# Packed dispatch rows, blocks read from register addresses, and expert weights loaded without gates

## The diff under test

Rows of one expert follow the rows of the one before without a gap, so `slots_x` has 2048 rows, is not filled, and the counts by blocks are no longer worked out ahead of the slots. A block is loaded as the 128 rows that start at its first row, an address that VectorE works out and SP holds in a register; one DMA brings one block (before: two), in a ring of 8 blocks (before: 12). ScalarE makes each block's column of result rows in `where`, adding a large number to rows outside the block. All experts are loaded at once; ScalarE makes five high halves ahead of the router's output, and GpSimd makes the low halves of five experts.

```diff
-    XRING = 12
+    XRING = 8
+    WIN = 2 * N - P
-    slots_x = nc.dram_tensor("slots_x", (NB * P, XW), F32, kind="Internal").ap()
+    slots_x = nc.dram_tensor("slots_x", (2 * N, XW), F32, kind="Internal").ap()
...
-            load_expert(0)
-            rows_of = slots_x.rearrange("(p a) d -> p a d", p=P)
-            sp.wait_ge(s_zero, 2)
-            for a, n in ((0, 11), (11, 10), (21, 10)):
-                sp.dma_start(rows_of[:, a:a + n, :], zeros[:, 0:n, :]).then_inc(s_fill, 16)
+            for q in range(E + 1):
+                load_expert(q)
...
-            for q in range(1, EARLY + 3):
-                load_expert(q)
...
-            for q, (gate_sem, count) in zip(range(EARLY + 3, E + 1, 2), ((s_to, 2), (s_sc[0], 8 * NT), (s_to, 3))):
-                sp.wait_ge(gate_sem, count)
-                load_expert(q)
-                load_expert(q + 1)
...
+                    regs = [sp.alloc_register(f"window{f}_{i}") for i in range(lo, min(lo + XRING, NB))]
+                    sp.load(regs, wini[0:1, lo:lo + len(regs)])
...
+                    sp.dma_start(xb[b % XRING], slots_x[bass.ds(at[b], P), :]).then_inc(s_xb[b % XRING], 16)
+                sp.wait_ge(s_win, f + 1)
+                windows(0)
                 for i in range(4):
                     sp.wait_ge(s_sc[i], 16 * NT // 2 * (f + 1))
...
+            def low_by_pool(q):
+                e = order[q]
+                pool.wait_ge(s_whi, q + 1)
+                pool.tensor_tensor(wl[:, e, :], w_raw[:, e, :], wh[:, e, :].bitcast(F32), ALU.subtract)\
+                    .then_inc(s_wlo_p, 1)
...
# ScalarE, in each block
+                        act.activation(where[:, b:b + 1], xb[b % XRING][:, D:XW], ACT.Identity,
+                                       bias=inv[:, b:b + 1]).then_inc(s_ix, 1)
# ScalarE, in the head
+                if 2 <= r <= 4:
+                    split_high(r - 2)
-            split_high(0)
+            split_high(3)
             logits_out(0, 0)
+            split_high(4)
             logits_out(0, 1)
+            for q in (5, 6):
+                split_high(q)
...
# VectorE, route
-                cnt = big[:, 0:E * NT].rearrange("p (e k) -> p e k", k=NT)
-                link(tt(cnt, bank[4][:, 0:E].unsqueeze(2).to_broadcast([P, E, NT]),
-                        kk[:, None, :].to_broadcast([P, E, NT]), ALU.is_gt))
-                link(red(nblk[:], cnt, AX.X, ALU.add))
                 before = big[:, 0:E * E].rearrange("p (e g) -> p e g", g=E)
-                link(tt(before, nblk[:, None, :].to_broadcast([P, E, E]), lt[:], ALU.mult))
+                link(tt(before, bank[4][:, None, 0:E].to_broadcast([P, E, E]), lt[:], ALU.mult))
...
# VectorE, shared expert
-                    if f == 0:
-                        for q in (i + 1,) if i < 6 else (2 * i - 5, 2 * i - 4):
-                            split_low(q)
+                    if i == 1:
+                        block_sums(f)
+                    if i == 3:
+                        block_table(f)
+                    if f == 0 and i:
+                        split_low(i + 6)
...
-            dve.memset(zeros[:, :, 0:D], 0.0).then_inc(s_zero, 1)
-            dve.memset(zeros[:, :, D:XW].bitcast(I32), NOWHERE).then_inc(s_zero, 1)
```

More of the change, by code:

```diff
@@ L42, in macaron_kernel @@
     RING = 4
-    XRING = 12
-    NQ, QRING = (NB + 1) // 2, XRING // 2
+    XRING = 8
+    WIN = 2 * N - P
     NSTK = 4
@@ L50, in macaron_kernel @@
     XW = D + 1
-    NOWHERE = 1 << 29
+    NOWHERE = float(1 << 29)
     STK = 6 * HD
@@ L84, in macaron_kernel @@
         att = xn
-        to_row = sb("to_row", [P, 4, NT], I32)
+        to_row = sb("to_row", [P, 4, NT])
+        ones_f = sb("ones_f", [P, 1])
+        part_no = sb("part_no", [P, 1])
         ident = sb("ident", [P, P])
@@ L105, in macaron_kernel @@
         lt = sb("lt", [P, E, E], BF16)
-        bno = sb("bno", [1, NB])
+        bno = sb("bno", [P, NB])
         gate = sb("gate", [P, 2, NT])
@@ L120, in macaron_kernel @@
         r1.close()
[L121 to L124, removed]
         r7 = ExitStack()
@@ L162, in macaron_kernel @@
         base = sb("base", [P, E], F32, r2)
-        bex = sb("bex", [1, NB], F32, r2)
+        cn = sb("cn", [P, E], F32, r2)
+        tab = sb("tab", [P, 3, E - 1], F32, r2)
+        sums = sb("sums", [P, 3], F32, r2)
+        diag = sb("diag", [P, 3, NB], F32, r2)
+        first = sb("first", [P, NB], F32, r2)
+        win = sb("win", [P, NB], F32, r2)
+        past = sb("past", [P, NB], F32, r2)
+        less_n = sb("less_n", [P, 1], F32, r2)
+        inv = sb("inv", [P, NB], F32, r2)
         bexi = sb("bexi", [1, NB + 1], I32, r2)
+        wini = sb("wini", [1, NB + 1], I32, r2)
+        where = sb("where", [P, NB], U32, r2)
         slot = sb("slot", [P, 2, NT], U32, r2)
@@ L198, in macaron_kernel @@
         r5.close()
-        xp += [sb(f"xp{i}", [P, 2, XW]) for i in range(2, QRING)]
+        xp += [sb(f"xp{i}", [P, 2, XW]) for i in range(2, XRING // 2)]
         xb = [xp[i // 2][:, i % 2, :] for i in range(XRING)]
@@ L209, in macaron_kernel @@
         s_wlo_v = sem("s_wlo_v")
+        s_wlo_p = sem("s_wlo_p")
         s_rw = sem("s_rw")
-        s_zero = sem("s_zero")
         s_eps = sem("s_eps")
         s_rb = sem("s_rb")
-        s_fill = sem("s_fill")
         s_dv = sem("s_dv")
@@ L233, in macaron_kernel @@
         s_slot = sem("s_slot")
+        s_cn = sem("s_cn")
+        s_sums = sem("s_sums")
+        s_tab = sem("s_tab")
         s_bex = sem("s_bex")
+        s_win = sem("s_win")
+        s_inv = sem("s_inv")
+        s_ix = sem("s_ix")
         s_sc = [sem(f"s_sc{i}") for i in range(4)]
         s_to = sem("s_to")
-        s_xb = [sem(f"s_xb{i}") for i in range(QRING)]
+        s_xb = [sem(f"s_xb{i}") for i in range(XRING)]
         s_xt = sem("s_xt")
@@ L296, in macaron_kernel @@
         order = [E] + list(range(E))
-        EARLY = 8
+        LOW_P = (2, 3, 4, 5, 6)
         NJ = NT + NB
@@ L356, in landed @@
         def landed(f, b):
-            r = b // 2 % QRING
-            return s_xb[r], 16 * (f * ((NQ - r + QRING - 1) // QRING) + b // 2 // QRING + 1)
+            r = b % XRING
+            return s_xb[r], 16 * (f * ((NB - r + XRING - 1) // XRING) + b // XRING + 1)
         def scattered(f, b):
@@ L405, in _, with windows, load @@
             sp.dma_start(rows_q[8:, :], within[:]).then_inc(s_msk, 16)
-            for q, (gate_sem, count) in zip(range(EARLY + 3, E + 1, 2), ((s_to, 2), (s_sc[0], 8 * NT), (s_to, 3))):
-                sp.wait_ge(gate_sem, count)
-                load_expert(q)
-                load_expert(q + 1)
             def blocks(f):
[L413 to L416, removed]
+                at = {}
+                def windows(lo):
+                    regs = [sp.alloc_register(f"window{f}_{i}") for i in range(lo, min(lo + XRING, NB))]
+                    sp.load(regs, wini[0:1, lo:lo + len(regs)])
+                    for i, reg in enumerate(regs):
+                        at[lo + i] = sp.snap(reg, donate=True, min_val=0, max_val=WIN)
+                def load(b):
+                    sp.dma_start(xb[b % XRING], slots_x[bass.ds(at[b], P), :]).then_inc(s_xb[b % XRING], 16)
+                sp.wait_ge(s_win, f + 1)
+                windows(0)
                 for i in range(4):
                     sp.wait_ge(s_sc[i], 16 * NT // 2 * (f + 1))
-                for q in range(QRING):
-                    load(q)
+                for b in range(XRING):
+                    load(b)
                 if f == 0:
@@ L425, in blocks @@
                     sp.dma_start(dec[:], masks[:, 0:SEQ]).then_inc(s_dcy, 16)
[L426 to L431, removed]
+                for b in range(XRING, NB):
+                    if b % XRING == 0:
+                        windows(b)
+                    sp.wait_ge(s_ix, f * NB + b - XRING + 1)
+                    load(b)
             def load_results(f):
@@ L529, in _ @@
             link(pool.tensor_copy(kk[:], iota_i[:, 0:NT]))
-            link(pool.iota(iota_i[0:1, 0:NB], pattern=[[P, NB]], base=0, channel_multiplier=0))
-            link(pool.tensor_copy(bno[:], iota_i[0:1, 0:NB]))
-            link(pool.memset(lt[:], float(P)))
+            link(pool.iota(iota_i[:, 0:NB], pattern=[[P, NB]], base=0, channel_multiplier=0))
+            link(pool.tensor_copy(bno[:], iota_i[:, 0:NB]))
+            link(pool.iota(iota_i[:, 0:1], pattern=[[0, 1]], base=0, channel_multiplier=1))
+            link(pool.tensor_copy(part_no[:], iota_i[:, 0:1]))
+            link(pool.memset(lt[:], 1.0))
             link(pool.affine_select(out=lt[:], in_=lt[:], compare_op=ALU.is_gt, fill=0.0, base=0,
@@ L537, in _ @@
                                     pattern=[[1, P]], channel_multiplier=-1))
+            link(pool.memset(ones_f[:], 1.0))
             pool.tensor_copy(ident_b[:], ident[:]).then_inc(s_const, 1)
@@ L546, in _ @@
                                pattern=[[-1, SEQ]], channel_multiplier=32).then_inc(s_place, 1)
```

(79 more changed lines are left out.)

## What the kernel has to compute

```python
x = x + 0.5 * _L0_ffn_ref(_layernorm(x), ...)      # 16 experts, top 2, plus one shared expert
x = x + _L0_attn_ref(_layernorm(x), ...)           # 16 heads of 16, causal, linear decay
x = x + 0.5 * _L0_ffn_ref(_layernorm(x), ...)      # same weights

# _L0_ffn_ref
probs = softmax(xt @ Wr.T + bias); topk_val, topk_idx = top_k(probs, 2)
w = topk_val / (sum(topk_val) + 1e-9)
y[e] = (silu(xt @ Wg[e]) * (xt @ Wu[e])) @ Wd[e]   # 256 -> 128 -> 256
routed = sum over the two chosen experts of w * y
shared = silu(xt @ sWg) * (xt @ sWu) @ sWd
return routed + shared
```

## Baseline

| | us |
|---|---|
| timed executions | 345.13, 346.90, 349.13 |
| median | 346.9 |
| span of the profiled execution | 348.3 |
| busy PE, DVE, ACT, POOL | 260.2, 245.2, 168.0, 156.8 |
| chain of waits: share of PE, DVE, DMA, POOL | 44%, 19%, 11%, 10% |

### Profiler output for the unedited kernel

How to read it: one execution, slowest core, us unless ns; L and a number is a source line. 1 busy time by engine, 2 the same in 40 slices (tenths; PEclk the granted TensorE clock), 3 DMA queues, 4 the chain that set the end, 5 groups by cost and what they waited for, 6 DMA issues and landing times.

```text
span 348.3 us, 6358 instructions
## 1 busy us (share of the span) xinstructions
PE 260.2 (75%) x1815; PEld 187.6 (54%) x1815; DVE 245.2 (70%) x800; ACT 168.0 (48%) x433; POOL 156.8 (45%) x248
## 2 busy tenths in 40 slices
PE   1827637999991788988999999988469089999900
PEld 0627525999980355544333333557257059999700
DVE  8787593788876971757899998458576018888725
ACT  3477431556553156457666677773523015655400
POOL 7207880476665003302767754310037704777620
PEclk9976865999996599998999999999859559999955
DMA  7996829155512507992533300000002261456037
GB/s 255 400 361 222 307 95 298 44 151 148 166 35 71 172 25 196 239 269 83 125 94 91 93 2 3 2 2 0 0 32 107 93 194 44 153 153 205 18 114 247
DMA packets 30472, 46.23 MB, mean 133 GB/s; under 512 B 5391, under 2 KB 23573, under 8 KB 30056
## 3 DMA queue, kind: packets, MB, share of 16 engines
q1 hardware_dynamic: 24776, 33.97, 31.5%
q0 software_dynamic: 5664, 11.87, 11.0%
HBM read 27.98 MB, written 20.61 MB: 140 GB/s over the span
## 4 chain that ended last, share of the span: by engine, by line
PE 44%; DVE 19%; DMA 11%; POOL 10%; issue 9%; ACT 4%; SPq 1%; POOLq 0%; DVEq 0%; ACTq 0%
PE bank L314 16%; PE bank L1074 6%; POOL slots_x L566 5%; PE bank L1037 5%; PE bank L1050 4%; POOL results L577 3%; PE bank L321 3%; PE bank L969 3%; DVE bank L1458 3%; DVE wl L1230 3%; DMA results<-ysb,xp 3%; DMA yg<-results 2%; DMA w_raw<-in_experts 2%; PE bank L878 2%; DVE xn L1245 2%
## 5 line engine op out<-in xcount | busy, mean ns | idle before, releaser
L577 POOL DMA_INDIRECT results<-ysb,xp x62 | 60.9, 983 | 51.5 <-issue 35.6
L1458 DVE CUSTOM_DVE_ANT_0 bank<-bank,dec 128x512 f32<-128x512 f32 (+3 forms) x128 | 60.1, 518 | 12.8 <-PE bank L1037 11.9
L842 ACT ACTIVATE ct<-bank 128x512 f32<-128x512 f32 (+1 forms) x96 | 44.7, 518 | 17.4 <-PE bank L1050 16.5
L566 POOL DMA_INDIRECT slots_x<-xn,slot x32 | 33.8, 1056 | 33.2 <-DVE slot L1307 24.2
L314 PE MATMUL bank<-wh,xT_h 128*128 x124 | 41.6, 336 | 1.5 <-DVE xT_l L1357 1.5
L722 ACT ACTIVATE xT_h<-bank 128x256 fp32r<-128x256 f32 x62 | 23.8, 385 | 38.7 <-PE bank L969 36.8
L623 POOL TENSOR_SCALAR_AFFINE_SELECT ct<-ct 128x256 f32<-128x256 f32 x64 | 24.7, 407 | 39.5 <-ACT ct L842 39.3
L676 ACT ACTIVATE sg<-bank 128x128 f32<-128x128 f32 x78 | 21.6, 277 | 38.0 <-PE bank L314 38.0
L1330 DVE TENSOR_TENSOR hm<-sg,bank 128x128 f32<-128x128 f32 x78 | 22.4, 287 | 24.8 <-ACT sg L676 24.7
L1357 DVE TENSOR_TENSOR xT_l<-bank,xT_h 128x256 fp32r<-128x256 f32 x62 | 26.3, 424 | 18.7 <-ACT xT_h L722 18.7
L1037 PE MATMUL bank<-stk_q,stk_k 96*128 96x512 bf16 (+3 forms) x128 | 34.3, 310 | 2.4 <-DMA stk_q<-parts_d 0.9
(11 more groups left out here) (188 smaller groups left out, 665.9 us busy)
## 6 DMA issues: line engine op xcount, KB each, us to landing
xp<-slots_x SPq DMA_DIRECT2D x30, 257.0 KB, 2.9
w_raw<-in_experts SPq DMA_DIRECT2D x17, 384.0 KB, 7.5
yg<-results SPq DMA_DIRECT2D x16, 256.0 KB, 4.8
slots_x<-zeros SPq DMA_DIRECT2D x2, 1285.0 KB, 11.4
parts_d<-part SPq DMA_DIRECT2D x6, 384.0 KB, 5.0
stk_k<-parts_d SPq DMA_DIRECT2D x8, 192.0 KB, 3.8
stk_q<-parts_d POOLq DMA_DIRECT2D x8, 192.0 KB, 4.4
slots_x<-zeros SPq DMA_DIRECT2D x1, 1413.5 KB, 7.2
```

Source lines behind the costliest of these rows:

```text
L566: pool.indirect_dma_start(slots_x, where, xn[:, t, :], None)\
L577: pool.indirect_dma_start(results, where, ysb[c % RING][:], None, bounds_check=4 * N - 1, oob_is_err=False).then_inc(s_ys[c % RING], 16)
L842: act.activation(ct[n % 6][:, a:b], bank[2 + i][:, 0:b - a], ACT.Exp).then_inc(s_exp, 1)
L1458: dve.tensor_tensor_reduce(s_i, s_i, dec[:, SEQ - w:SEQ], 1.0, NEG, ALU.add, ALU.max, mmax[g % 2][:, n % G * QT + i:n % G * QT + i + 1])\
```

## Expected

The first layer's block start, then bound by the dispatch's landing, gains 1.0 + 0.6 + 0.6 - 0.6 = 1.6 us; the second layer's, set by dispatch and landing, gains 0.6: 346.9 - 1.6 - 0.6 = 344.7 us, range 341.3 to 347.8.

## Timing with the edit

New time over old: 1.0069, so slower.

| | before | after |
|---|---|---|
| median of 20 executions, us | 347.46 | 349.18 |
| lowest to highest, us | 343.6 to 350.2 | 346.09 to 351.75 |
| span of the profiled execution, us | 348.3 | 347.1 |
| busy PE, DVE, ACT, POOL, us | 260.2, 245.2, 168.0, 156.8 | 260.8, 246.9, 179.3, 165.9 |

The kernel became slower: the ratio to the kernel before is 1.0069, 95% interval 1.0045 to 1.0094, so 1.6 to 3.3 us. The ratio leaves out slow executions, those over 1.5% above the fastest of their kernel, so it is not that of the two medians (1.005). The two profiled executions alone say the contrary (348.3 against 347.1 us). Executions of the kernel before take 1.7 to 1.8 us more than their spans, so the profiled one lasted about 350.1 us: above the three executions timed at first, and at the top of the range here. So the spans of the pair can't be subtracted.

The account below looks back on a forecast made before the run.

Parts of the forecast that it names:

- VectorE's low halves would no longer release the blocks: First layer's block start: without gates and five low halves on VectorE, blocks could start at 52.9 us, 1.0 us gained.
- the 18 small instructions of the new block table: VectorE, shared expert: they fit barely into time freed by the low halves, and could become the last release.
- 0.6 us from two fewer instructions in the routing: Routing, both layers: slots come earlier by two instructions at 0.30 us each, about 0.6 us in each layer.
- 0.6 us from a dispatch less disturbed by VectorE's low halves: First layer's dispatch: GpSimd, whose last instruction took 1.55 us beside low halves, loses less to them, 0.6 us gained.
- 0.6 us lost to two of ScalarE's high halves between the router's logits: First layer's router: two ScalarE high halves between the logits add an estimated 0.6 us to the chain.
- The zero fill off the chain: Zero fill, like the larger memory traffic, was off the chain at both places, so removing it brings nothing directly.
- Block loads from register addresses stay hidden: Start of the blocks: these loads come after the dispatch's landing and hide behind 2.72 us of filler matmuls.
- ScalarE's extra column per block fits into its wait: Block stages: the extra column fits into ScalarE's 0.32 us wait for TensorE.
- The strongest way to the other side: Block stages: the extra column does not fit, each of 62 blocks takes 0.1 us longer, giving 350.9 us.

Follow-up runs that it names:

- second pair of traces: Neither kernel edited, one more profiled execution each of the kernel before and the changed kernel; as a whole they took 348.71 and 348.88 us.

## Afterwards

### Why the prediction was wrong

It said 344.7 us, 2.2 us less than the 346.9 known then; measured were medians of 349.18 against 347.46 us, and a ratio of 1.0069, 0.69% more. The first layer's blocks were to start 1.6 us earlier, at 52.3 us; they started 1.8 and 1.6 us later in two pairs of traces.

**The step that failed: what GpSimd's low halves do to VectorE.** The prediction took the five low halves off VectorE and had no term for them on GpSimd, beside VectorE's routing. They cost 4.1 us on the path that sets the end, more than the rest of the change won, and that is why the kernel became slower. While GpSimd subtracts two tiles that lie in SBUF, VectorE's routing instructions with two SBUF inputs wait for the end of the subtraction: three of them took 1.79, 1.47 and 1.78 us instead of 0.30, the first dispatch instruction came at 30.20 us instead of 25.93, and the first layer's blocks started at 55.70 instead of 53.90 us (54.75 against 53.14 in a second pair of traces). Three runs show that this is the cause. With GpSimd filling the same tiles with zeros, busy even longer but reading nothing, the three instructions took 0.29 us again, the blocks started at 50.98 us and the kernel took 344.88 us. With the five low halves back on VectorE and all else as in the changed kernel, the three instructions took 0.29 us too, the blocks started at 51.41 us and the kernel took 346.66. With nothing changed but four unused subtractions added on GpSimd beside the routing, the kernel before took 349.59 against 347.34 us.

The Trainium skill has this rule on its page "SBUF — State Buffer", in the section "Who interferes with whom": a VectorE instruction with two SBUF inputs contends with a GpSimd instruction that reads SBUF, not with one that only writes. The same page of the Trainium skill adds in "Summary: rules for kernel authors" that the second of the two to issue is blocked until the first has finished. The traces here agree: 1.79 us beside a subtraction, to 0.2 us behind its end, and 0.29 us beside a zero fill.

**The other terms.**
- VectorE's low halves would no longer release the blocks: right. They ended at 52.88 us, 2.7 us ahead of the dispatch's landing, with the 18 small instructions of the new block table among them; these did not become a limit. The dispatch did release them, but at 55.56 us and not at the 52.3 forecast.
- 0.6 us from two fewer instructions in the routing: right. The second layer shows it by itself, 0.69 us from the count of the rows to the landing of the dispatch.
- 0.6 us from a dispatch less disturbed by VectorE's low halves: not shown. From its first instruction to the end of its last the dispatch took 23.64 and 23.62 us in two traces of the changed kernel, and 24.53 and 23.43 in two of the kernel before.
- 0.6 us lost to two of ScalarE's high halves between the router's logits: too much. From the start of ScalarE's last `xnT_h`, the router's input, to the first routing instruction it was 3.46 and 3.48 us in the kernel before and 3.70 in the changed one, 0.2 more (4.01 in its second trace, where TensorE's matmuls and not the high halves lie on the chain).
- The zero fill off the chain, so nothing gained without it: wrong. In the first trace of the kernel before, VectorE's fill of the zero tile, 2.40 us, lay on the head's chain ahead of the first statistics at 3.88 us. Without it these began at 3.4 to 3.7 us in four traces out of five, and at 4.89 in the first of the changed kernel, whose rows landed late. The routing began at 17.25 to 17.60 us where GpSimd filled zeros, did nothing or subtracted in pieces, against 18.16 and 18.49 in the kernel before. The changed kernel itself had none of this gain, with 18.86 and 18.43 us; why, the runs do not separate.
- Block loads from register addresses stay hidden: the first block was transposed right behind the filler matmuls, at 58.42 us.
- ScalarE's extra column per block fits into its wait: right. In the second layer's steady part a block takes 1.399 us (nine steps from 303.66 to 316.25), and took 1.398 before. The strongest way to the other side that the prediction named, this column at 0.1 us a block, did not come about.

With GpSimd's reading alone taken out the kernel took 344.88 us, where 344.7 had been forecast. That the two are so close is partly luck: its blocks started at 50.98 us, 1.3 us ahead of the forecast 52.3, by a gain ahead of the routing that the sum did not have, and the kernel before had a median of 347.34 us beside it and not 346.9.

**What stays open.** The traces give 1.6 to 1.8 us lost up to the first layer's blocks and about 0.7 won in the second layer's dispatch, so about 1.0 us in all, where 1.6 to 3.3 were measured. The rest has not been assigned. Single traces differ by more than this rest in stages behind: a stage of blocks takes 51.5 to 51.7 us or 53.0 to 53.6 in both kernels, with TensorE's granted clock at 0.81 to 0.99 or at 0.50 in the 3 us behind the six filler matmuls at its head, and the stretch from the first layer's last scatter to the second layer's row count took 145.2 to 148.5 us in the eight traces. Whether the change makes the long lengths more frequent, two traces of each kernel can't say.

### What to carry to other kernels

An idle GpSimd is not free work space for VectorE: before elementwise work moves there, look at what VectorE does in the same stretch, and at how many inputs of each instruction lie in SBUF. It is dear beside a chain of short, dependent VectorE instructions that something waits for, since each short one can lose most of a long one of GpSimd (1.5 us of 1.8 here). When an engine's load is taken off the chain, price its new place by the chain that runs there, not by the idle time of the engine that takes it over.

### What the runs showed of the hardware that was not expected

- A VectorE instruction of 0.29 us with two SBUF inputs took up to 1.78 us beside a GpSimd subtraction of 128x768 and ended 0.2 us after one of GpSimd's instructions did. With one input, or with one in SBUF and one in PSUM, it took 0.29 us inside such a subtraction.
- The wait depends on the length of the GpSimd instruction: 0.9 to 1.2 us beside subtractions of 1.47 us, at most 0.23 us with the same five subtractions cut into 30 pieces of 128x128.
- Those pieces are dear: 0.46 us each (median) against 1.79 to 1.85 for 128x768, that is 2.8 us for six. An estimate from the two: about 0.2 us of each GpSimd subtraction does not depend on its size.
- The same stage of 31 blocks took 51.5 to 51.7 or 53.0 to 53.6 us, and nothing between, in sixteen cases; the short ones are those in which TensorE's granted clock was 0.81 to 0.99 over the 3 us behind the six filler matmuls, the long ones those in which it was 0.50 there.
